# Expert sums by accumulating DMAs into two buffers, and second products in three 16-bit passes for chosen pairs

**Trace summary.** One profiled execution on the slowest core, in us unless ns is written; L12 is line 12 of the kernel. 1 busy time (PEld: TensorE's weight loads), 2 busy tenths in 40 slices (PEclk: granted clock), 3 DMA queues, 4 the chain that ended last, 5 costly groups with the idle time before them and its releaser, 6 DMA issues.

```text
span 312.3 us, 6681 instructions
## 1 busy us (share of the span) xinstructions
PE 288.9 (92%) x2307; PEld 127.9 (41%) x2307; DVE 224.9 (72%) x720; ACT 213.5 (68%) x418; POOL 151.4 (48%) x125
## 2 busy tenths in 40 slices
PE   2987978999799999999999999999999999999995
PEld 2876843543243344343444334343434323323232
DVE  4997894799558896989699896787767465922135
ACT  1454597697479776977788777976667676556650
POOL 5242425737650498409970798137802681433061
PEclk9999799999799999999999999999999999999999
DMA  3990001820173127101630146012720173127111
GB/s 86 212 189 8 3 0 34 192 52 0 29 176 73 36 61 181 35 2 49 164 98 3 38 118 128 28 35 48 164 65 16 42 172 79 35 60 181 37 34 34
DMA packets 48065, 23.38 MB, mean 75 GB/s; under 512 B 6928, under 2 KB 47520, under 8 KB 48032
## 3 DMA queue, kind: packets, MB, share of 16 engines
q1 hardware_dynamic: 47152, 22.92, 30.9%
q10 hardware_dynamic: 880, 0.05, 0.2%
HBM read 20.59 MB, written 2.36 MB: 73 GB/s over the span
## 4 chain that ended last, share of the span: by engine, by line
PE 58%; DVE 8%; ACT 7%; issue 6%; POOL 2%; DVEq 0%; ACTq 0%; POOLq 0%
PE bank L893 28%; PE bank L879 20%; ACT h L609 4%; PE bank L848 2%; ACT L539 2%; PE bank L782 2%; DVE hw L1357 1%; DVE wd L1360 1%; PE bank L808 1%; PE bank L864 1%; PE bank L908 1%; PE bank L816 1%; ACT L543 1%; PE bank L929 1%; POOL rstd L408 1%
## 5 line engine op out<-in xcount | busy, mean ns | idle before, releaser
L609 ACT ACTIVATE h<-bank,b_c 128x1024 f32<-128x1024 f32 x128 | 136.2, 1113 | 40.3 <-PE bank L879 39.5
L893 PE MATMUL bank<-h,w_s 128*64 128x512 f32 x504 | 123.3, 611 | 0.0
L1370 DVE SCALAR_TENSOR_TENSOR wy<-bank,b_c,gb 128x512 f32<-128x512 f32 x63 | 46.8, 746 | 48.3 <-PE bank L893 48.2
L879 PE MATMUL bank<-xt,w_hi 64*128 64x512 f16 x512 | 76.9, 379 | 1.0 <-ACT h L609 0.7
L287 POOL TENSOR_TENSOR acc<-acc,wy 128x512 f32<-128x512 f32 x46 | 65.2, 1417 | 14.6 <-DVE wy L1370 12.0
L893 PEld LDWEIGHTS bank<-h,w_s 128*64 128x64 f32 x504 | 30.9, 137 | 52.4 <-issue 50.3
L287 POOL TENSOR_TENSOR acc<-wy 128x512 f32<-128x512 f32 x8 | 10.1, 1268 | 84.5 <-PE bank L929 83.0
L879 PE MATMUL bank<-xt,w_lo 64*128 64x512 f16 x256 | 48.6, 376 | 0.0
L879 PEld LDWEIGHTS bank<-xt,w_hi 64*128 64x128 f16 x512 | 19.4, 94 | 42.2 <-ACT h L609 18.7
L1097 DVE BATCH_NORM_STATS2 st<-x 128x6 f32<-128x64 f32 x128 | 17.7, 212 | 16.9 <-POOL x L424 13.2
L387 POOL TENSOR_TENSOR rstd<-veps,neg_half 128x8 f32<-128x8 f32 x8 | 14.2, 1773 | 23.1 <-DVE veps L1111 22.0
(11 more groups left out here) (138 smaller groups left out, 420.2 us busy)
## 6 DMA issues: line engine op xcount, KB each, us to landing
gb<-gates_dram SPq DMA_DIRECT2D x128, 128.0 KB, 4.8
out_dram<-out_s SPq DMA_DIRECT2D x7, 256.0 KB, 2.3
w<-in_L_ffn_W_dram SPq DMA_DIRECT2D x2, 512.0 KB, 6.0
x<-in_x_dram SPq DMA_DIRECT2D x2, 256.0 KB, 3.1
x<-in_x_dram SPq DMA_DIRECT2D x1, 512.0 KB, 3.9
w_s<-in_L_ffn_W_dram SPq DMA_DIRECT2D x1, 512.0 KB, 7.8
gates_dram<-wdt SPq DMA_DIRECT2D x8, 32.0 KB, 1.8
out_dram<-out_s SPq DMA_DIRECT2D x2, 128.0 KB, 1.8
```

The source lines that it names most:

```text
L609: act.activation(h32[c % BUFS][:, :], z_p[c % 2][:, :], ACT.Gelu, bias=b1_c[:, c:c + 1], scale=1.0 / WSCALE).then_inc(S["h_ready"], 1)
L879: ins = pe.matmul(z_p[c % 2][:, k * HALF:(k + 1) * HALF], w[rows, c * P:(c + 1) * P], xt[g % 2][rows, part * HALF:(part + 1) * HALF], star ...
L893: ins = pe.matmul(y_p[e % 2][k * C:(k + 1) * C, :], w2_s[:, c, :], h32[c % BUFS][:, k * HALF:(k + 1) * HALF], start=(c == HALVES * e), sto ...
L1370: dve.scalar_tensor_tensor(out=wy[e % WBUFS][:, :], in0=y_p[e % 2], scalar=b2_c[:, e:e + 1], in1=gb[e][:, :], op0=ALU.add, op1=ALU.mult).t ...
```

**Timings so far.**

- time, median of 3 runs: 315.15 us (314.41 to 315.63)
- the profiled execution's own time: 314.11 us
- its span in the trace: 312.3 us
- PE busy: 288.9 us (92%)
- DVE busy: 224.9 us (72%)
- ACT busy: 213.5 us (68%)
- POOL busy: 151.4 us (48%), of it 75.3 us in the 54 additions of L287
- mean granted TensorE clock: 0.989
- `xf` on DVE (L1126), 128x512, between 100 and 280 us: 1671 ns each
- store of `out_s`, 256 KB, issue to landing: 2.3 us
- DMA queue 1, share of 16 engines: 30.9%

**Computes.**

```python
w_dense = sum(one_hot(top_i, E) * softmax(top_w))           # gates, two of eight not zero
for e in range(E):                                          # E = 8, D = 64, H = 256
    h = gelu(xf @ W1[e] + b1[e])                            # exact gelu
    out = out + w_dense[:, e:e + 1] * (h @ W2[e] + b2[e])
```

**Patch.** The second products of the pairs in `SPLIT` (26 of 64) are made by three 16-bit passes: upper half of `h` (read in place as bf16) by `w2_hi`, the same by `w2_lo`, and the low half `h_lo` by `w2_hi`. VectorE makes `h_lo` with one 128x1024 subtraction for each half of the hidden layer (`POOL_UNITS` is empty). `w2_hi` and `w2_lo` are made once by GpSimd in turn 0. In all groups but the last, `weigh` of expert 0 writes `acc` itself, and the seven other experts are added to it by DMAs that accumulate, issued by GpSimd; `acc` has two buffers, so that the DMA of the next group no longer waits for the transposition of this one.

```diff
+SPLIT = {1: (3, 7), 2: (0, 3, 7), 3: (0, 3, 7), 4: (0, 3, 7), 5: (0, 3, 6, 7), 6: (0, 1, 3, 6, 7), 7: (0, 1, 2, 3, 4, 5)}
+POOL_UNITS = {}
+LOW_BUFS = 4
...
+        w2_hi = sb("w2_hi", [P, UNITS, C], F16)
+        w2_lo = sb("w2_lo", [P, UNITS, C], BF16)
...
+        h_lo = [sb(f"h_lo{i}", [P, GT], BF16) for i in range(LOW_BUFS)]
...
-        acc = sb("acc", [P, HALF])
+        acc = [sb(f"acc{i}", [P, HALF]) for i in range(2)]
...
+        h_hi = [upper(t[:, :]) for t in h32]
...
+        def wait_added(eng, g, e):
+
+            if g < GROUPS - 1:
+                eng.wait_ge(S["acc_by_dma"], 16 * ((EXPERTS - 1) * g + e))
+            elif e > 0:
+                eng.wait_ge(S["acc_added"], e)
 
         def add_expert(eng, g, e):
 
             eng.wait_ge(S["wy_ready"], EXPERTS * g + e + 1)
-            if e == 1:
-                if g > 0:
-                    eng.wait_ge(S["flipped"], g)
-                first = wy[0]
+            if e > 1:
+                wait_added(eng, g, e - 1)
+            elif 0 < g < GROUPS - 1:
+                wait_added(eng, g - 1, EXPERTS - 1)
+            if g < GROUPS - 1:
+                eng.dma_start(acc[g % 2][:, :], wy[e % WBUFS][:, :], accum_op=ALU.add).then_inc(S["acc_by_dma"], 16)
             else:
-                eng.wait_ge(S["acc_added"], added(g, e - 1))
-                first = acc
-            eng.tensor_tensor(acc[:, :], first[:, :], wy[e % WBUFS][:, :], ALU.add).then_inc(S["acc_added"], 1)
+                eng.tensor_tensor(acc[g % 2][:, :], acc[g % 2][:, :], wy[e % WBUFS][:, :],
+                                  ALU.add).then_inc(S["acc_added"], 1)
+
+        def low_of_h(eng, g, c, done):
+
+            e = c // HALVES
+            eng.wait_ge(S["h_ready"], UNITS * g + c + 1)
+            eng.wait_ge(S["mm2_done"], EXPERTS * g + e - LOW_BUFS // HALVES + 1)
+            eng.tensor_tensor(h_lo[c % LOW_BUFS][:, :], h32[c % BUFS][:, :], h_hi[c % BUFS],
+                              ALU.subtract).then_inc(S[done], 1)
...
+                pe.wait_ge(S["w2_split"], 1)
+                last = HALVES * (e + 1) - 1
+                for c in range(HALVES * e, last + 1):
+                    for w in (w2_hi, w2_lo):
+                        for k in range(2):
+                            pe.matmul(y_p[e % 2][k * C:(k + 1) * C, :], w[:, c, :],
+                                      h_hi[c % BUFS][:, k * HALF:(k + 1) * HALF],
+                                      start=(c == HALVES * e and w is w2_hi), stop=False, skip_group_check=True)
+                if lows_until(g, last, False) > 0:
+                    pe.wait_ge(S["low_by_dve"], lows_until(g, last, False))
...
+                for c in range(HALVES * e, last + 1):
                     for k in range(2):
-                        ins = pe.matmul(y_p[e % 2][k * C:(k + 1) * C, :], w2_s[:, c, :],
...
+                        ins = pe.matmul(y_p[e % 2][k * C:(k + 1) * C, :], w2_hi[:, c, :],
+                                        h_lo[c % LOW_BUFS][:, k * HALF:(k + 1) * HALF],
+                                        start=False, stop=(c == last), skip_group_check=True)
...
 # weigh, on VectorE
-                if e >= WBUFS:
-                    dve.wait_ge(S["acc_added"], added(g, max(e - WBUFS, 1)))
-                elif g > 0:
-                    dve.wait_ge(S["acc_added"], added(g - 1, e + EXPERTS - WBUFS))
-                dve.scalar_tensor_tensor(out=wy[e % WBUFS][:, :], in0=y_p[e % 2], scalar=b2_c[:, e:e + 1], in1=gb[e][:, :],
+                if e == 0 and g > 1:
+                    dve.wait_ge(S["flipped"], g - 1)
+                elif e > WBUFS:
+                    wait_added(dve, g, e - WBUFS)
+                elif e > 0 and g > 0:
+                    wait_added(dve, g - 1, e + EXPERTS - WBUFS if e < WBUFS else WBUFS)
+                to = acc[g % 2] if e == 0 else wy[e % WBUFS]
+                dve.scalar_tensor_tensor(out=to[:, :], in0=y_p[e % 2], scalar=b2_c[:, e:e + 1], in1=gb[e][:, :],
...
 # step p of a turn, on VectorE
+                    if p > 0:
+                        lows(g, p - 1)
+                    elif g > 0:
+                        lows(g - 1, EXPERTS - 1)
```

More of the change, by code:

```diff
@@ L40, with is_split, on_pool, lows_until @@
 HALF = GT // 2
+SPLIT = {1: (3, 7), 2: (0, 3, 7), 3: (0, 3, 7), 4: (0, 3, 7), 5: (0, 3, 6, 7), 6: (0, 1, 3, 6, 7), 7: (0, 1, 2, 3, 4, 5)}
+POOL_UNITS = {}
+LOW_BUFS = 4
+def is_split(g, e):
+    return e in SPLIT.get(g, ())
+def on_pool(g, c):
+    return c in POOL_UNITS.get(g, ())
+def lows_until(g, c, pool):
+    return sum(1 for i in range(g + 1) for n in range(UNITS if i < g else c + 1)
+               if is_split(i, n // HALVES) and on_pool(i, n) == pool)
 def build(nc, x, W_in, dt_bias, A_log, D_param, ln_gamma, ln_beta, W_out, Wg, bg, W1, b1, W2, b2, out):
@@ L183, in build @@
             idx_ready gap_ready tanh_ready gates_ready hot_ready hw_ready wd_ready
-            wdt_psum wdt_sbuf gates_stored z_psum h_ready mm2_done wy_ready acc_added
-            flipped out_ready out_done""".split()
+            wdt_psum wdt_sbuf gates_stored z_psum h_ready mm2_done wy_ready acc_added acc_by_dma
+            flipped out_ready out_done w2_high w2_split low_by_dve low_by_pool""".split()
         S = {n: sem(n) for n in names}
@@ L271, in copied @@
             return IMAGES * (g - 1) + b
-        def added(g, e):
-            return (EXPERTS - 1) * g + e
+        def wait_added(eng, g, e):
[3 more added lines that the diff above has]
+                eng.wait_ge(S["acc_added"], e)
         def add_expert(eng, g, e):
             eng.wait_ge(S["wy_ready"], EXPERTS * g + e + 1)
-            if e == 1:
-                if g > 0:
-                    eng.wait_ge(S["flipped"], g)
-                first = wy[0]
-            else:
-                eng.wait_ge(S["acc_added"], added(g, e - 1))
-                first = acc
-            eng.tensor_tensor(acc[:, :], first[:, :], wy[e % WBUFS][:, :], ALU.add).then_inc(S["acc_added"], 1)
+            if e > 1:
[4 more added lines that the diff above has]
+                eng.dma_start(acc[g % 2][:, :], wy[e % WBUFS][:, :], accum_op=ALU.add).then_inc(S["acc_by_dma"], 16)
+            else:
+                eng.tensor_tensor(acc[g % 2][:, :], acc[g % 2][:, :], wy[e % WBUFS][:, :],
[6 more added lines that the diff above has]
+                              ALU.subtract).then_inc(S[done], 1)
         N_CONV, N_FFN = 16 * 7, 16 * 4
@@ L437, in fill, with split_w2, lows @@
                 scales_in(3)
+            def split_w2():
+                pool.wait_ge(ffn_loaded, N_FFN)
+                pool.tensor_copy(w2_hi[:, :, :], w2_s[:, :, :]).then_inc(S["w2_high"], 1)
+                pool.wait_ge(S["w2_high"], 1)
+                pool.tensor_tensor(w2_lo[:, :, :], w2_s[:, :, :], w2_hi[:, :, :],
+                                   ALU.subtract).then_inc(S["w2_split"], 1)
+            def lows(g, e):
+                for c in range(HALVES * e, HALVES * (e + 1)):
+                    if is_split(g, e) and on_pool(g, c):
+                        low_of_h(pool, g, c, "low_by_pool")
             def turn(g):
@@ L441, in turn @@
                 for p in range(EXPERTS):
+                    if p > 0:
+                        lows(g, p - 1)
+                    elif g > 0:
+                        lows(g - 1, EXPERTS - 1)
+                    if p == 7 and g == 0:
+                        split_w2()
                     if p >= 5:
@@ L890, in second_product @@
                     pe.wait_ge(S["o_copied"], copied(FILL_Y, 0))
-                for c in range(HALVES * e, HALVES * (e + 1)):
+                if not is_split(g, e):
+                    for c in range(HALVES * e, HALVES * (e + 1)):
+                        for k in range(2):
+                            ins = pe.matmul(y_p[e % 2][k * C:(k + 1) * C, :], w2_s[:, c, :],
+                                            h32[c % BUFS][:, k * HALF:(k + 1) * HALF],
+                                            start=(c == HALVES * e), stop=(c == HALVES * e + 1),
+                                            skip_group_check=True)
+                    ins.then_inc(S["mm2_done"], 1)
+                    return
+                pe.wait_ge(S["w2_split"], 1)
+                last = HALVES * (e + 1) - 1
+                for c in range(HALVES * e, last + 1):
+                    for w in (w2_hi, w2_lo):
+                        for k in range(2):
+                            pe.matmul(y_p[e % 2][k * C:(k + 1) * C, :], w[:, c, :],
[3 more added lines that the diff above has]
+                    pe.wait_ge(S["low_by_dve"], lows_until(g, last, False))
+                if lows_until(g, last, True) > 0:
+                    pe.wait_ge(S["low_by_pool"], lows_until(g, last, True))
+                for c in range(HALVES * e, last + 1):
                     for k in range(2):
-                        ins = pe.matmul(y_p[e % 2][k * C:(k + 1) * C, :], w2_s[:, c, :],
```

(24 more changed lines are left out.)

**Outcome.** Change in run time: +3.2%.

The kernel became slower: 325.09 us (324.06 to 326.94, 4 runs) against 315.16 us, a ratio of 1.032 (95% interval 1.027 to 1.038). The prediction was 306 us, 298 to 321.

A forecast was written before the change was run, and what follows sets the result against it. TensorE was taken to bound the kernel where the change acts. Gains of 3 us in turns 1 to 4 and nearly all of 8.2 in turns 5 to 7, about 10, gave 305 us; GpSimd's queue made it 306, range 298 to 321.

The forecast's parts named there:

- TensorE bounds the middle turns: Middle turns: TensorE was taken as the bound, busy 33.75 of 34 us, against 29.23 for VectorE.
- A three-pass product takes 1.32 us and saves 0.55: Second products on TensorE: twelve f16 matmuls, 1.32 us, replace 1.87 us in f32; 26 pairs save 14.3 us.
- A subtraction costs 1.25 us, and the lost additions of GpSimd give VectorE back 4 us a turn: VectorE, middle turns: three pairs' subtractions add 7.5 us, 4 us come back without GpSimd's additions, leaving about 33 us.
- The middle turns keep half their gain, since VectorE is nearly full: Turns 1 to 4, 11 pairs: of 6.0 us saved on TensorE, 3 us remain, with VectorE at about 33 us.
- The turns of groups 5 to 7 yield nearly all, less a us: Turns 5 to 7, 15 pairs: nearly all of 8.2 us is gained, less a us of waits, as VectorE has room.
- one us, for GpSimd's queue: GpSimd's queue behind the DMAs: adds one us to the forecast, from 305 to 306 us.
- the strongest rival: Seven serial accumulating DMAs: over 4.9 us each outlasts a 34 us turn; at 5.5, about 335 us; slower given 0.22.

**Why the prediction was wrong.**

**What caused the outcome.** The seven additions of a group became seven DMAs of 256 KB, each issued only when the one before had landed. Such a link takes 3.8 us at its fastest (3.3 to land, 0.5 to issue again) and up to 7.2 beside the loads of the gates, 4.7 in the mean of group 6, so a group's sum takes about 33 us. Before, the last turns were 32.3, 29.6 and 28.1 us apart; in the changed kernel they are 32.9, 33.3 and 32.3, which is 8.5 of the 11.4 us by which the span grew. VectorE stood up to 5.5 us for a `wy` buffer until a DMA had landed, and TensorE waited behind it and for the sum itself. Taking the serial wait away, with two chains side by side and the same DMAs, brought the kernel from 325.1 to 309.4 us (the kernel before took 314.1 beside it); taking away the loads of the gates of groups 1 to 7 that stretch the links, and leaving the chain serial, brought it to 312.2 us. Another 4.0 us were lost before the first sum was transposed, and 0.9 us behind the last; the middle turns gave back 1.9.

**TensorE bounds the middle turns.** Right in the main: with the three-pass products the distance of two transpositions fell from 33.85 to 33.03 us, and TensorE stayed busy for 33.3 of 34 us.

**A three-pass product takes 1.32 us and saves 0.55.** Mis-sized. It takes 1.46 us and saves 0.41, 10.7 us over 26 pairs instead of 14.3. The twelve matmuls were priced by six matmuls of the first products with as many columns (0.66 us); in the three-pass product six take 0.73 us. Why was not tested.

**A subtraction costs 1.25 us, and the lost additions of GpSimd give VectorE back 4 us a turn.** Close: the median subtraction took 1.22 us, the mean 1.34. With the sums by DMAs and no product split VectorE's busy time fell from 224.9 to 198.5 us, 3.3 us for each of 8 turns, and by 4.1 to 5.6 us in stretches of 34 us in the middle turns. The Trainium skill, in GPSIMD Engine Reference, section Specifications, says that GpSimd shares its SBUF interface with VectorE and that instructions of VectorE with two SBUF inputs meet contention; the trace agrees, `xf` has two such inputs and fell from 1671 to 692 ns. Without that room the splits would have failed by themselves: the split pairs with GpSimd's additions in place of the DMAs filled VectorE to 33 of 34 us and took 329.4 us.

**The middle turns keep half their gain, since VectorE is nearly full.** The number came out by luck. A turn gained 0.82 us, which is half of the forecast 1.65 but two thirds of the 1.23 that three products saved at their measured price. What is missing, 0.4 us a turn, is a new wait of 0.48 us for a gelu of ScalarE; VectorE was busy for 31.8 to 32.8 of 34 us. The third of these turns gained 0.3 us only, and 0.8 again with two chains.

**The turns of groups 5 to 7 yield nearly all, less a us.** This is the step that failed. It was written as if TensorE and VectorE alone could bound the late turns: the chain of DMAs stood in the sum with one us, for GpSimd's queue, and was kept for the sentence on the strongest rival. There it was held against the length of a middle turn, 34 us, so that a link had to exceed 4.9 us. But one such chain has to fit every turn, and the last ones were 29.6 and 28.1 us long before the change; with seven links the limit was about 4.0 us, and the fastest link is 3.8. The links of group 6 were 4.7 us in the mean, short of 4.9, and the kernel was slower all the same. The rows for this stood in the trace before: the last three transpositions of the sums were at 239.17, 268.79 and 296.93 us. And in the middle turns, where the seven took 34.4 to 34.7 us, 4.9 each, the chain was already longer than the turn: the first sum was complete some 5 us ahead of its transposition, the fourth 1 us, and so it did not show there. With the chain out of the way the step comes out at half: with two chains side by side the three late distances were 3.7 us shorter with the splits than without (1.2, 0.0 and 2.5), against the 7.2 forecast. The link was also priced too low: the plain store landed in 2.3 us, the accumulating DMA of the same size in 3.2 at the least, 3.7 in the median. The rival's own sum was too low as well: 38.5 us in place of 33.8 for seven turns is 33 us more, about 348 us and not 335. No run had such links throughout. The Trainium skill, in DMA: Bandwidth & Descriptors, section Anatomy of one DMA, gives about 2.0 us and bytes over 436e3 for a DMA of this path; that is an estimate of 2.6 us for 256 KB, and the measurement decides against it here.

**Left out of the sum.** The turn of group 0 has its own price. Splitting `w2` on GpSimd (3.8 us there, the only work of the split pairs that comes so early) falls beside VectorE's work on the next groups, and the wait for DMA landings holds back GpSimd's other work. With the split pairs alone the first transposition came at 108.1 us, with the DMA sums alone at 109.3, instead of 105.4; without splits and with two chains it came at 102.8. And a wait of TensorE costs more than its length. After the wait of 2.5 us in the last turn its matmuls were slow at once (a pair took 0.68 us where it had taken 0.39), the granted clock was 0.61 of full speed in the stretch of 300 to 304 us, 0.50 from 304 to 308 and 0.61 from 308 to 312, that is, the lower of the two levels, 1.2 GHz instead of 2.4, for most of it. Waits of 0.4 and 3.4 us followed within it, and an expert's first twelve matmuls behind them took 2.68 us instead of 1.40.

**The split pairs are worth nothing here, in any of three settings.** With one chain they gave 1.1 us (326.2 to 325.1), about what the kernel before differed by between the two batches (315.2 and 314.1); with two chains 0.0 (309.37 to 309.36), and with GpSimd's additions the kernel with them took 15.3 us more than the one before. With one chain, what they gain is waited away: the first DMA of group 6 was issued at 274.18 us with them and at 273.42 without, its last at 304.06 and 302.74. With two chains the 6.2 us gained between the first and the last transposition are paid with 5.2 us ahead of the first and 0.6 at the end.

**What stays open.** The 5.2 us ahead of the first transposition hold about 1 us from the very start of the kernel, which no run isolates. That the splitting of `w2` costs the most of the rest is argued from the timelines: it was not tried at another place. The two-chain kernels leave the odd experts' sum out, so a whole kernel with two chains would have to add a second transposition or addition a group; its price wasn't measured. What makes TensorE wait for a gelu in the middle turns was not tested either.

**What to carry to other kernels.**

Work that is moved from an engine to DMAs takes its dependences along: multiply the landing and reissue time of one DMA by the number of serial steps, and hold it against the shortest stage, not the typical one. Here two independent chains moved the same bytes and hid the landing. When a stage shrinks at the end of a pipeline, a fixed-length chain that was hidden comes out there. One-time preparation has to be priced by what it stands beside, even on an engine that is half idle: here 5.2 us were lost ahead of the loop's first transposition with two chains, nearly the 6.2 that the passes gained in it, and about 1 of them has another cause.

**What the runs showed of the hardware.**

- An accumulating DMA of 128 rows of 2 KB in SBUF, issued by GpSimd, lands in 3.2 us at the least, in 3.3 us in the median without the gate loads of groups 1 to 7, in 3.7 with them, and in 7.3 at the most; GpSimd is busy for 0.88 us to issue it, and 0.5 us pass from landing to the next issue.
- With two such chains side by side a DMA lands more slowly (4.3 and 5.5 us in the median), yet the kernel took 309.4 us in place of 325.1.
- VectorE's two-input operations were slower beside GpSimd's work: the subtraction that makes `h_lo` took 1217 ns in the median and up to 2984 in the changed kernel, and 1643 in the mean in the kernel with the split pairs and GpSimd's additions, where those additions rose from 1.42 to 1.73 us in the mean.
- TensorE's granted clock fell after waits: to 0.50 in the stretch of 84 to 88 us of the changed kernel, after 4.0 us without work, and to 0.61 in the one of 300 to 304 us, after 2.5 us without. In the kernel with two chains and no splits, where the wait at the first place was 0.8 us, it stayed at 1.00 from 76 to 88 us.
